# Value products in double rounds, maximum products 35 tiles ahead, transposed maxima at tile 8, in a cross-attention kernel

**Trace summary.** The page is one execution under the profiler, slowest core; times in us unless marked ns, Lnnn a source line. Parts: engine busy times, 40 slices in busy tenths (PEclk is TensorE's granted clock), DMA queues, the critical chain, the costliest instruction groups (busy, mean ns, idle before and its releaser), DMA issues.

```text
span 267.9 us, 5124 instructions
## 1 busy us (share of the span) xinstructions
PE 246.5 (92%) x1316; PEld 109.4 (41%) x1316; DVE 208.6 (78%) x292; ACT 180.5 (67%) x348; POOL 55.4 (21%) x112
## 2 busy tenths in 40 slices
PE   8699999999799999989999898899998999899995
PEld 2347484635334333433333332333333233233484
DVE  4899897588987888887888887898888789606066
ACT  2265765761267978878788886887878788788500
POOL 9603030002320210202112021020215422100062
PEclk9799999999858999999999999999999999999999
DMA  6859999991572461743426253662653651121355
GB/s 201 299 176 384 329 268 403 406 305 44 201 159 72 90 139 60 165 103 83 118 68 162 60 142 106 154 138 75 147 105 84 168 111 45 41 75 51 108 194 211
DMA packets 28383, 41.87 MB, mean 156 GB/s; under 512 B 3792, under 2 KB 11984, under 8 KB 28368
## 3 DMA queue, kind: packets, MB, share of 16 engines
q1 hardware_dynamic: 28368, 41.70, 54.0%
HBM read 22.32 MB, written 18.97 MB: 154 GB/s over the span
## 4 chain that ended last, share of the span: by engine, by line
PE 60%; ACT 13%; DVE 9%; DMA 8%; issue 5%; SPq 3%; DVEq 0%; ACTq 0%; POOL 0%; POOLq 0%
PE ps L710 18%; PE ps L722 18%; ACT probs L485 11%; PE ps L646 8%; DMA qs<-m_rows 7%; PE ps L735 5%; PE ps L692 5%; PE ps L666 3%; SPq L211 3%; DVE neg_max L555 3%; PE ps L639 2%; DVE xn L539 2%; DVE stats L511 1%; DMA xin<-x 1%; DVE parts L547 1%
## 5 line engine op out<-in xcount | busy, mean ns | idle before, releaser
L555 DVE TENSOR_REDUCE neg_max<-ps 128x2 f32<-128x1024 f32 x128 | 151.5, 1220 | 27.5 <-PE ps L692 27.3
L485 ACT ACTIVATE probs<-ps 128x512 f32<-128x512 f32 x256 | 135.7, 604 | 35.7 <-PE ps L710 30.2
L710 PE MATMUL ps<-qs,ks 51*128 51x512 f32 x256 | 96.6, 463 | 12.2 <-ACT probs L485 8.3
L692 PE MATMUL ps<-ks,qs 48*128 48x512 f32 x256 | 94.0, 480 | 1.9 <-DVE neg_max L555 1.7
L710 PEld LDWEIGHTS ps<-qs,ks 51*128 51x128 f32 x256 | 43.7, 190 | 79.6 <-ACT probs L485 65.3
L722 PE MATMUL ps<-probs,v_st 128*32 128x512 f32 x512 | 68.9, 611 | 0.7 <-ACT o_sb L471 0.3
L692 PEld LDWEIGHTS ps<-ks,qs 48*128 48x128 f32 x256 | 40.8, 189 | 12.9 <-DVE neg_max L555 7.4
L344 POOL TENSOR_TENSOR m_parts<-neg_max,zeros 128x16 bf16<-128x16 f32 x16 | 3.5, 221 | 156.1 <-DVE neg_max L555 156.1
L419 ACT ACTIVATE lnT<-ps,lnc 128x512 f32<-128x512 f32 x24 | 16.9, 775 | 7.2 <-PE ps L639 7.0
L722 PEld LDWEIGHTS ps<-probs,v_st 128*32 128x32 f32 x512 | 10.6, 108 | 18.8 <-ACT probs L485 12.2
L427 ACT ACTIVATE parts<-ps 128x512 fp32r<-128x512 f32 x16 | 9.6, 599 | 12.8 <-PE ps L646 9.7
(11 more groups left out here) (44 smaller groups left out, 135.8 us busy)
## 6 DMA issues: line engine op xcount, KB each, us to landing
qs<-q_rows SPq DMA_DIRECT2D x32, 192.0 KB, 3.6
ks<-k_rows SPq DMA_DIRECT2D x32, 192.0 KB, 4.6
q_rows<-parts SPq DMA_DIRECT2D x8, 512.0 KB, 5.1
k_rows<-parts SPq DMA_DIRECT2D x8, 512.0 KB, 5.1
unit_out<-o_sb SPq DMA_DIRECT2D x16, 256.0 KB, 2.1
cin<-context SPq DMA_DIRECT2D x4, 512.0 KB, 4.4
q_rows<-parts SPq DMA_DIRECT2D x8, 256.0 KB, 5.3
k_rows<-parts SPq DMA_DIRECT2D x8, 256.0 KB, 5.1
```

The costliest lines, as they stand in the source:

```text
L485: nc.scalar.activation(probs[:, q % 4, s % G, :], st_ps[RING["tile", m]], ACT.Exp, scale=SCALE)\
L555: nc.vector.tensor_reduce(neg_max[:, g, :, h, t], scores, AX.X, ALU.max, negate=True).then_inc(s_red, 1)
L692: r = nc.tensor.matmul(bank[:, i, :], qs[own, g, j // 2, bass.ts(t, P)], ks[own, g, j // 2, :], start=True, stop=True)
L710: nc.tensor.matmul(st_ps[RING["tile", m]], ks[own, g, j // 2, bass.ts(t, P)], qs[own, g, j // 2, :], start=True, stop=True).then_inc(s_st, 1)
```

**Old kernel.**

| | before |
|---|---|
| median of 3 runs | 270.51 us (269.55 to 271.1) |
| profiled execution, its own time | 269.7 us |
| its span | 267.9 us |
| mean granted clock of TensorE | 0.975 |
| TensorE busy | 246.5 us, 92% |
| VectorE busy | 208.6 us, 78% |
| ScalarE busy | 180.5 us, 67% |
| GpSimd busy | 55.4 us, 21% |

**Task.**

```python
qh = split_heads(layer_norm(x,   ln_q_g, ln_q_b) @ w_q.T)     # (4, 16, 512, 16)
kh = split_heads(layer_norm(ctx, ln_k_g, ln_k_b) @ w_k.T)
vh = split_heads(layer_norm(ctx, ln_v_g, ln_v_b) @ w_v.T)
attn = softmax(einsum("bhqp,bhkp->bhqk", qh, kh) / 4, axis=-1)
ctx = einsum("bhqk,bhkp->bhqp", attn, vh)
return x + merge_heads(ctx) @ w_fc.T + b_fc
```

**Modification.** A quad no longer has its own round of value products. Behind the last score of every odd quad two rounds stand together, those of the quads three and two earlier. Maximum products run 35 tiles ahead in place of 28; since 35 is odd, the half of the array that a maximum product takes is switched, so that it stays opposite to the score beside it. The maxima of the next unit are transposed ahead of tile 8 of a unit in place of tile 10. ScalarE copies a unit's output after tile 7 in place of tile 6, and its waits on value products are renumbered to match.

```diff
--- before.py
+++ after.py
@@ -37,9 +37,9 @@
 MROWS = 3
 TILES = T * G
 QUADS = T * UNITS
-LEAD = 28
+LEAD = 35
 LAG = 2
-MT_AT = TILES - 6
+MT_AT = 8
 SLOTS = [e for m in range(TILES * UNITS) for e in ([("max", m // TILES)] if m % TILES == MT_AT else []) + [("tile", m)]]
 RING = {slot: n % 3 for n, slot in enumerate(SLOTS)}
 EPS = 1e-5
@@ -481,10 +481,10 @@
                             max_rows(b + 1, 0, 0, RING["max", g])
                     act.wait_ge(s_st, TILES * UNITS * b + m + 1)
                     if s % G == 0:
-                        act.wait_ge(s_pv, QUADS * b + max(q - 3, 0 if first or q else -3))
+                        act.wait_ge(s_pv, QUADS * b + (max(q - 3, 0) if first or q >= LAG else q - 3))
                     nc.scalar.activation(probs[:, q % 4, s % G, :], st_ps[RING["tile", m]], ACT.Exp, scale=SCALE)\
                       .then_inc(s_exp, 1)
-                    if s == 4 * LAG - 2 and not (m == s and first):
+                    if s == 7 and not (m == s and first):
                         unit_output(b, g - 1) if g else unit_output(b - 1, UNITS - 1)
 
             max_rows(0, 0, 0, 1)
@@ -687,7 +687,7 @@
                     pe.wait_ge(s_red, (TILES * UNITS * b + n % (TILES * UNITS)) // 2 - 1 if isinstance(b, int)
                                else TILES * UNITS // 2 * b + n % (TILES * UNITS) // 2 - 1)
                 bank = early_mx if is_zero(b) and n < 2 * EARLY_PAIRS else mx_ps[j // 2]
-                i = 1 - j % 2
+                i = j % 2
                 own = slice(SIDE * i, SIDE * i + ROWS)
                 r = nc.tensor.matmul(bank[:, i, :], qs[own, g, j // 2, bass.ts(t, P)], ks[own, g, j // 2, :],
                                      start=True, stop=True)
@@ -751,10 +751,9 @@
                     score_tile(b, m, last)
                     if m + LEAD < bound:
                         max_tile(b, m + LEAD)
-                    if j == 1 and q >= LAG:
-                        values_product(b, q - LAG)
-                    elif j == 1 and not first:
-                        values_product(b - 1, QUADS + q - LAG)
+                    if j == G - 1 and q % 2 and not first:
+                        for p in (q - LAG - 1, q - LAG):
+                            values_product(b, p) if p >= 0 else values_product(b - 1, QUADS + p)
                     if last and (q, j) in EARLY_OUT:
                         pe.wait_ge(s_red, TILES * UNITS * B // 2)
                         output_tile(*EARLY_OUT[q, j])
```

**Predicted.** TensorE was taken to set the pace, with ScalarE and VectorE nearly full. 181 us in place of 160, 5 at the end and 4 at the start made +30 us, less at most 2.3 in 120: 300 us, range 284 to 312.

**Outcome.** Slower: a run takes 33.3% more time than it did.

The changed kernel takes 360.71 us (median of 4 runs, 359.86 to 361.27), against 270.81 us for the kernel before beside it: a ratio of 1.333, 95% interval 1.327 to 1.338. The forecast had been slower, but 300 us, with 312 us as its upper bound. Ratios leave out executions that took over 1.5% longer than the fastest of their kernel.

What follows compares the result with a forecast made beforehand.

Steps and rivals of the forecast that it cites:

- The cut pair starves VectorE: Attention loop: during the double value block VectorE has one reduction in hand, 1.18 us, then starves until the pair is complete.
- The order of waits from the end of one double round to the start of the next: Attention loop, after the block: 0.5 us until the split pair is complete, three reductions of 1.18, 0.43 until the rounds start.
- Two value rounds take 2.0 us: Attention loop: the two value rounds together hold TensorE 2.0 us, within 6.5 us for eight tiles in place of 5.6.
- the forecast 13.1: Attention loop: 16 tiles take 13.1 us against 11.2, with 0.2 us for the transpose in each unit.
- 181 us for the 221 tiles that still carry a maximum product: Main part of the loop: these 221 tiles take 181 us, where 228 took 160.
- 9 us more for a longer start and end: Last 35 tiles: 5 us more than the last 28; seven more maximum products ahead of the loop: 3.5 reductions, 4 us.
- The earlier transpose gives back at most the wait for the maximum rows, 2.3 us in 120: Transpose in the attention loop: moving it earlier saves at most the wait for the maximum rows, 2.3 us in 120.

**Why the forecast was right in direction and wrong in size.**

The main cause of the measured outcome: behind every eighth score product two rounds of value products stand together, between the first and the second maximum product of one pair (the two that one reduction of VectorE reads). VectorE starves across them, TensorE then waits for reductions, and in this rhythm the clock of TensorE falls from 1.00 to about 0.67 in the loop, so that the two value rounds take 3.45 to 3.57 us where two single ones took 2.0. Sixteen tiles (a tile is one score product) take 17.05 us in place of 11.2. With every maximum product issued twice, pure extra work, the clock of the loop came back to 0.93 to 1.00 and the changed kernel fell from 360.7 to 327.2 us; the same extra work in the kernel before cost it 7 to 10 us. So the low clock costs at least 33 us of the 90, and the waits and the new order at full clock cost the rest.

Point by point:

- **The cut pair starves VectorE: right.** VectorE waits 3.83 us behind a double round for the second product of a pair. With double rounds and 34 tiles ahead, which makes the pairs whole, the kernel took 312.1 us. With single rounds and cut pairs, at full clock, a quad (four tiles) took 3.27 us, where the kernel before needs 2.8. At nearly full clock on both sides, with the doubled maximum products, the cut was worth 21.1 us (327.2 against 306.1).
- **The order of waits from the end of one double round to the start of the next: nearly right.** The forecast counted 0.5 us until the pair is complete, three reductions of 1.18 and 0.43 until the rounds start, 4.47 us, and 0.2 more with a transpose. The trace shows 4.83 us (192.96 to 197.79) and, with a transpose, 5.00 (184.39 to 189.39). In the first of these the reductions start 0.87 us after the double round and not 0.5, at clock 0.51; the steps behind that are as counted.
- **Two value rounds take 2.0 us: wrong, the step that failed.** That figure was read where the clock was 1.00 and carried over as if the clock could not answer to the change. It measured 3.45 to 3.57 us at clock 0.50 to 0.52. Over sixteen tiles this is 3.0 of the 3.95 us that 17.05 lies above the forecast 13.1. At full clock, with whole pairs, a double round did take 1.85 us: the price was right for the other level.
- **181 us for the 221 tiles that still carry a maximum product: wrong by that step.** From the first score product (75.97 us) to the start of the last maximum product (305.9) they took 230 us, 49 of the 61 us by which the forecast fell short.
- **9 us more for a longer start and end: too small.** The start was sized about right: the first score product comes 4.8 us later than before (75.97 against 71.18), where 4 were counted. The end was not: from the last maximum product to the end of the last value round 38.2 us went by (305.9 to 344.1) in place of 22.1 (231.1 to 253.2), 16 us more where 5 were counted. The last double rounds, which have no maximum products beside them, ran at low clock in part too: from 314.95 to 317.96 us one took 3.0, at clock 0.60.
- **The earlier transpose gives back at most the wait for the maximum rows, 2.3 us in 120: the wait did go, the time did not come back.** Neither the changed kernel nor the one with single rounds, whole pairs, 34 tiles ahead and the transpose at tile 8 shows that wait any more, yet the latter took 286.1 us, 14 us more than before.

The Trainium skill's page TensorE: Matmul & The Clock Gate (Part 1, on the clock gate) tells that the clock is set by how busy TensorE has lately been, and lists two levels, 1.2 and 2.4 GHz. The second part agrees with this trace: 0.50 and 1.00 are what stands in all stretches of half a microsecond but those in which it changes. As to the first, in the changed kernel the fall came after a stretch in which TensorE waited for reductions (busy 2.77 of 3.11 us), and the rise toward the end of a double round without gaps or up to 1.5 us behind it. The kernel with single rounds and cut pairs does not fit it as plainly: TensorE was busy 38.23 of 38.65 us at clock 0.50, and 23.16 of 26.96 us at 1.00. The measurement decides: the busy share alone does not tell the level here.

How the 90 us divide can be put together only as an estimate, because the steps act on each other: 14 for the longer lead and the earlier transpose (286.1 against 272.1), 21 for the cut, some 10 for the doubling at full clock (306.1 less 286.1, less the 10 that doubled maximum products cost the kernel before), and some 43 for the clock (33.5 and those 10).

What stays open: which property of the rhythm decides the level. With single rounds and cut pairs TensorE was idle for 6 of 40 us and kept the clock at 1.00 from 130 to 250 us, after 0.57 from 90 to 130 us; with double rounds it lost it though it waited 2 of 40 us (low clock itself makes the matmuls longer and the waits shorter). Both the doubling (clock 0.83 with whole pairs) and the cut on top of it (0.67) push the same way. No run set the clock alone. The nearest to it is the kernel with single rounds and cut pairs, whose clock changed between two stretches of the same work: eight quads took 38.65 us at 0.50 and 26.96 at 1.00.

**What to carry to other kernels.**

Before value products or any long block are gathered, look at which half-finished group of another engine's input the block falls into; a block belongs between groups, as it stood before this change: cutting the pair cost 21 us at nearly full clock. A duration read at full clock holds only at that clock, 1.85 us for a double round here against 3.45 to 3.57 at half of it: where a change makes TensorE work in bursts with waits between them, give a case at the lower clock a price and a chance. Extra matmuls into the same place are a cheap test of such a suspicion: if more work makes the kernel faster and the granted clock rises with it, as here from about 0.67 to 0.93 to 1.00 with 33.5 us gained, the low clock was a cost.

**What was not expected of the hardware.**

In the changed kernel the full clock arrived after the dense block and was spent in the sparse stretch, and the next dense block ran at half clock again: 0.52 in the double round, 1.00 in the 3.1 to 3.3 us with waits, 0.50 in the next double round. So it went through the loop: from 100 to 300 us the median value product is booked 1.06 us, where the kernel before had 0.59 from 100 to 220. And with single rounds and cut pairs the same order of work stood first at low clock, 4.73 us a quad (109.44 to 114.17 us), and later at full clock, 3.27, with no change in the program between them.
